# Half-width products for the chunk inverses, and an x product in 64x64 tiles

## The chip, the cores and the metric

The kernel runs on all 8 cores of one Trainium2 chip. Each core takes one half of one of the four sequences, so there is no exchange between cores. The metric is device microseconds of the slowest core.

## The reference, cut to what matters

Two networks follow each other. The first is a gated delta rule over a sequence of 512 tokens with 16 heads of 64 channels; the second a two-layer local attention block. The change touches the delta rule alone:

```python
def step(s, inp):                       # scanned over the tokens, s is 64x64 per head
    qt, kt, vt, at, bt = inp
    s = s * at[..., None]
    u = jnp.einsum('bhd,bhdv->bhv', kt, s)
    s = s + bt[..., None, None] * (kt[..., None] * (vt - u)[..., None, :])
    out = jnp.einsum('bhdv,bhd->bhv', s, qt)
    return (s, out)
```

Around it stand a norm and a short convolution (stage a), the projections of q, k, v and alpha, a norm per head, the output product and a feed-forward part; everything is float32.

## The kernel before, in words

`stage_b` holds the delta rule. It works on head pairs (`b`, 0 to 7) and on chunks of 64 tokens (`s`, 0 to 7). Two chunks lie side by side on the 128 partitions, so a head pair has four columns of chunks (`c`), two row halves (`q`) and two heads (`h`): 16 blocks of 64x64.

For each head pair three things are done.

**Levels.** `level(b, l)` (L427, products at L442) multiplies k and q of neighbouring groups of 2^l tokens. VectorE masks the result into `em` (`take_level`, L853) and scales k and q for the next level (`grow_kq`, L868); GpSimd does the same for `kr` (L1118). Six levels.

**Inverses.** The triangular matrix of each chunk is inverted by doubling. Level 0 is written down directly (`start_tT`, L873, and `start_t`, L878). For levels 1 to 5, `times_t` (L457) multiplies the new part of `em` by the inverse so far (`td`) into the PSUM tile `wk`; ScalarE copies that into `ysb` (`copy_y`, L694); `t_times` (L474) multiplies by the inverse from the left; VectorE subtracts the result from the columns that the level changes (`take_t`, L895) and turns the tile by 32x32 blocks (`turn_t`, L883). `take_t` reads 32 of the 64 columns per chunk, those picked by `halves`: in groups of 2^l, every first group at levels 1 to 4, every second one at level 5. The products compute all 64.

**The chain.** The state `st` passes through the chunks one after the other. `chain_x` (L386) multiplies k and q of chunk `s` by the state, both at once: 128 columns of weights per head, k's 64 in one row half of the output `xo` and q's in the other. `take_x` (L842) subtracts the k part from the values; `chain_u` (L400) applies the inverse; `copy_u` (L690) brings it to SBUF; `chain_s` (L412) makes the change of the state, which `take_s` (L831) adds; `chain_o` (L423) adds the chunk's own part onto q's half of `xo` in PSUM, for chunks 2 to 7. The chunks 0 and 1 give no output of their own. `take_o` (L818) reads `xo` for the output.

A float32 matmul stands in the trace as two weight loads and two matmul instructions, a transpose as one of each.

**Order.** The order on each engine is written out by hand. `step(b)` on TensorE (L556) weaves the levels and inverses of head pair `b` into the chain of head pair `b-1` and the projections of `b+1` (`prep_q`, `prep_k`, `prep_a`, `prep_ssq` at L513 and L520, `prep_v` at L528, `prep_bb` at L537); `turn_k` (L484), `turn_y` (L548) and `project` (L554) end it. `step(b)` on VectorE (L958) and ScalarE (L745) hold their own orders. In step 0 there is no chain. After step 7 the chain of the last head pair runs alone. Engines wait for each other by counting semaphores; the waits stand at the head of each helper. All queues are in order.

Of the kernel before, what the change touches and what calls it, by code (L numbers as in the profile page):

```python
# [8 lines left out]
ALU = mybir.AluOpType  # L9
ACT = mybir.ActivationFunctionType  # L10
AX = mybir.AxisListType

P = 128
# [3 lines left out]
C = 128  # L17
# [4 lines left out]
Q = 64  # L22
LEVELS = 6
NS = T // Q
FIRST = C // Q
SECOND = C // 4
TC = NC * Q
# [28 lines left out]
def view(t, offset, dims, parts=P, part0=0):  # L56

    row = 1
    for s in t.shape[1:]:
        row *= s  # L60
    return bass.AP(tensor=t, offset=part0 * row + offset, ap=[[row, parts]] + [list(d) for d in dims])


def halves(t, offset, n, second, count, outer=None, parts=P, part0=0):

    dims = [[2 * n, count // (2 * n)], [1, n]] if n > 1 else [[2, count // 2]]
    return view(t, offset + (n if second else 0), ([outer] if outer else []) + dims, parts, part0)
# [63 lines left out]
def delta_tiles(nc, ctx):  # L131

    sb = lambda n, s: ctx.enter_context(nc.sbuf_tensor("b_" + n, s, F32))
    ident64 = sb("ident64", [P, Q])
    sqb = sb("sqb", [P, 2, T]); qs = sb("qs", [P, T]); kr2 = [sb(f"kr{i}", [P, T]) for i in range(2)]; al = sb("al", [P, T])
    ka = sb("ka", [P, T])
    kq = [sb(f"kq{i}", [P, 2 * T]) for i in range(3)]
    tot = sb("tot", [P, 2 * T]); totc = [sb(f"totc{i}", [P, NS]) for i in range(2)]

    nrm = sb("nrm", [P, 2, NC, 2]); nre = sb("nre", [P, 2, NC, 2])  # L140
    rn = [sb(f"rn{i}", [P, 2, NC, 2]) for i in range(3)]
    bk = sb("bk", [P, NC, 2]); bk2 = sb("bk2", [P, NC, 2 * DK])
    bv = [sb(f"bv{i}", [P, NC, 2, DK]) for i in range(3)]

    em = sb("em", [P, LEVELS * 4, TC])
    ysb = sb("ysb", [P, 2, TC])
    td = [sb(f"td{i}", [P, 2, TC]) for i in range(2)]
    tT = [sb(f"tT{i}", [P, 2, TC]) for i in range(2)]
    mt = [sb(f"mt{i}", [P, 2, TC]) for i in range(3)]
    kh = [sb(f"kh{i}", [P, NC, P]) for i in range(2)]  # L150

    st = sb("st", [P, DK]); xsb = sb("xsb", [P, 2, DK]); us = sb("us", [P, 2, DK])
    yt = sb("yt", [P, NCF, 2, DK]); ysq = sb("ysq", [P, NCF, 2, DK]); yss = sb("yss", [P, NCF * 2])
    ysd = sb("ysd", [P, NCF * 2]); yr = sb("yr", [P, NCF * 2]); yn = sb("yn", [P, NCF, 2 * DK])
    yT = sb("yT", [P, TF]); qk = sb("qk", [P, T]); qkd = sb("qkd", [P, NCF, 2]); g1 = sb("g1", [P, T])
    return dict(sqb=sqb, qs=qs, kr2=kr2, al=al, ka=ka, kq=kq, tot=tot, totc=totc, nrm=nrm, nre=nre, rn=rn, bk=bk, bk2=bk2, bv=bv,
                em=em, ysb=ysb, td=td, tT=tT, mt=mt, kh=kh, st=st, xsb=xsb, us=us, yt=yt, ysq=ysq, yss=yss, ysd=ysd, yr=yr,
                yn=yn, yT=yT, qk=qk, qkd=qkd, ident64=ident64, g1=g1)
# [136 lines left out]
def stage_b(nc, io, keep, wts, tiles, signals):  # L295

    with ExitStack() as ctx:
        sb = lambda n, s: ctx.enter_context(nc.sbuf_tensor("b_" + n, s, F32))
# [36 lines left out]
        def block_rows(q):  # L335
            return slice(q * Q, (q + 1) * Q)

        def cols(c):

            return slice(c * Q, (c + 1) * Q)  # L340

        def rows(h):
            return slice(h * DK, (h + 1) * DK)

        def e_slot(l, h):
            return 4 * l + 2 * h
# [26 lines left out]
        def _(pe):  # L373

            def chain_x(b, s):

                p, (c, q) = (b - 1) % 3, divmod(s, 2)
                pe.wait_ge(s_done.sem, s_done.at(0, b, s))
                if s == 1:
                    pe.wait_ge(kq_up.sem, kq_up.at(0, b - 1))  # L380
                    pe.wait_ge(o_done.sem, o_done.at(0, b - 1))
                    if b == 1:

                        pe.wait_ge(gate_done, 1)
                for h in range(2):
                    mm = nc.tensor.matmul(xo[:, h, s * Q:(s + 1) * Q], kq[p][rows(h), s * C:(s + 1) * C],  # L386
                                          st[rows(h), :], start=True, stop=True)
                mm.then_inc(x_mm.sem, 1)

            def chain_u(b, s):  # L390
# [56 lines left out]
            def times_t(b, l):  # L447

                pe.wait_ge(lvl_done.sem, lvl_done.at(0, b, l + 1))
                if l == 1:  # L450
                    pe.wait_ge(t_start.sem, t_start.at(0, b))
                else:
                    pe.wait_ge(t_up.sem, t_up.at(0, b, l - 1))
                for c in range(NC):
                    for h, q in ((0, 0), (1, 1), (1, 0), (0, 1)):
                        r = block_rows(q)
                        mm = nc.tensor.matmul(wk[r, h, cols(c)], em[r, e_slot(l, h), cols(c)], td[b % 2][r, h, cols(c)],  # L457
                                              start=True, stop=True)
                mm.then_inc(y_mm.sem, 1)

            def t_times(b, l):

                pe.wait_ge(y_copy.sem, y_copy.at(0, b, l))
                if l == 1:
                    pe.wait_ge(tT_start.sem, tT_start.at(0, b))
                else:
                    pe.wait_ge(tT_up.sem, tT_up.at(0, b, l - 1))
                for c in range(NC):
                    for h, q in ((0, 0), (1, 1), (1, 0), (0, 1)):
                        r = block_rows(q)  # L470
                        y, t = ysb[r, h, cols(c)], tT[b % 2][r, h, cols(c)]
                        if l == LEVELS - 1:
                            y, t = t, y
                        mm = nc.tensor.matmul(wk[r, h, cols(c)], t, y, start=True, stop=True)  # L474
                mm.then_inc(z_mm.sem, 1)

            def turn_k(b):
# [201 lines left out]
        def _(act):  # L679
# [11 lines left out]

            def copy_y(b, l):
                act.wait_ge(y_mm.sem, y_mm.at(0, b, l))
                nc.scalar.activation(ysb[:, :, :], wk[:, :, 0:TC], ACT.Copy).then_inc(y_copy.sem, 1)  # L694

            def rms(b):
                act.wait_ge(y_sum.sem, y_sum.at(0, b))
# [109 lines left out]
        def _(dve):  # L807
# [78 lines left out]
            def take_t(b, l):  # L886

                n, last = 1 << l, l == LEVELS - 1
                dve.wait_ge(z_mm.sem, z_mm.at(0, b, l))
                if last:  # L890
                    dve.wait_ge(tT_up.sem, tT_up.at(0, b))
                elif l == 1:
                    dve.wait_ge(t_start.sem, t_start.at(0, b))
                v = halves((tT if last else td)[b % 2], 0, n, last, TC, [TC, 2])
                nc.vector.tensor_tensor(v, v, halves(wk, 0, n, last, TC, [512, 2]), ALU.subtract).then_inc(t_up.sem, 1)  # L895

            def sum_y(b):
                dve.wait_ge(y_sq.sem, y_sq.at(0, b))
# [137 lines left out]
            dve.wait_ge(beta_done, 1)  # L1036
            for prepare in (norms, scale_v, scale_alpha, start_kq):
                prepare(0)
            dve.wait_ge(wts["m_in"], 16 * wts["m_loads"])
            for b in range(HP):  # L1040
                step(b)
# [904 lines left out]
```

## Time and profile before

| | us |
|---|---|
| median of 3 runs (lowest, highest) | 484.82 (481.9, 485.56) |
| the profiled execution, its own time | 482.11 |
| its span on the slowest core | 480.3 |
| spans of the eight cores | 470.7 to 480.3 |

The profile shows one execution, on its slowest core (core 5). Levels, inverses and chain lie between about 30 and 302 us of the span; stage a comes before and the rest of the first network and the second one after. "Busy" of TensorE counts from the start of a matmul to its end, and matmuls overlap in the pipeline; PEld are its weight loads. The clock in the page's line PEclk and in the windows is the share of full speed that TensorE was granted (1.00 is 2.4 GHz, 0.50 is 1.2 GHz).

### The profile page before, as it was taken

To read this page: it belongs to the slowest core of one execution; us is meant where nothing else is said; L and a number is where in the kernel's file an instruction comes from. 1 tells how busy PE (TensorE), PEld (TensorE's weight loads), DVE (VectorE), ACT (ScalarE), POOL (GpSimd) and SP (SyncE) were. 2 spreads that over 40 slices of the span, in tenths; PEclk is the share of its full clock that TensorE was granted. 3 is DMA by queue.
4 is the path that set the end of the run, shared out by engine and by line. 5 is a ranking of instruction groups with operands and counts; after the bars stand their busy time and mean duration, and the time that the engine had idled before them with its cause. 6 is when DMAs were issued, how large, how long until landed. Compare 5 with 4: busy or idle time off the path is not lost. (4 is left out here: it accounts for less than half of the span.)

```text
span 480.3 us, 14485 instructions; the slowest of 8 cores (470.7 to 480.3 us)
## 1 busy us (share of the span) xinstructions
PE 389.8 (81%) x6155; PEld 302.0 (63%) x6155; DVE 314.3 (65%) x596; ACT 184.5 (38%) x410; POOL 160.8 (33%) x215
## 2 busy tenths in 40 slices
PE   3768898897998988988978868476679978589986
PEld 2347677686686785866868845263357765367764
DVE  4275777868867777687677632446985747975532
ACT  4524242342442434423421211141455743365642
POOL 2346475952932745528336310000310001300000
PEclk9979999999999999999997975577955999656876
DMA  6881000000000000000000000000000000000000
GB/s 171 255 245 45 3 4 3 3 3 3 3 4 3 3 4 2 4 1 4 3 2 4 3 1 1 0 0 1 0 0 1 1 2 0 0 0 1 0 1 16
DMA packets 8083, 9.64 MB, mean 20 GB/s; under 512 B 1066, under 2 KB 6612, under 8 KB 8020
## 3 DMA queue, kind: packets, MB, share of 16 engines
q1 hardware_dynamic: 8020, 8.73, 6.3%
q8 instruction: 49, 0.80, 0.7%
q14 instruction: 14, 0.11, 0.1%
HBM read 8.53 MB, written 0.20 MB: 18 GB/s over the span
## 5 line engine op out<-in xcount | busy, mean ns | idle before, releaser
L694 ACT ACTIVATE b_ysb<-b_wk 128x512 f32<-128x512 f32 x40 | 23.9, 598 | 68.4 <-PE b_wk L457 68.4
L457 PE MATMUL b_wk<-b_td,b_em 64*64 64x64 f32 x1280 | 47.5, 223 | 2.0 <-DVE b_em L853 1.7
L457 PEld LDWEIGHTS b_wk<-b_td,b_em 64*64 64x64 f32 x1280 | 42.4, 137 | 5.2 <-DVE b_em L853 4.1
L1812 POOL TENSOR_TENSOR d_qx<-d_qx,d_qc 128x1024 f32<-128x1024 f32 x6 | 14.1, 2349 | 93.9 <-DVE d_qx L1687 93.9
L690 ACT ACTIVATE b_us<-b_cu 64x128 f32<-64x128 f32 x64 | 17.3, 270 | 69.9 <-PE b_cu L400 69.6
L1104 POOL TENSOR_TENSOR b_mt<-b_mt,b_em 128x192 f32<-128x192 f32 x48 | 38.6, 804 | 14.7 <-DVE b_em L853 14.6
L442 PE MATMUL b_lv<-b_kq,b_kr 64*64 64x64 f32 x1536 | 37.9, 230 | 6.1 <-issue 3.3
L853 DVE TENSOR_TENSOR b_em<-b_lv,w_masks 128x512 f32<-128x512 f32 x48 | 32.6, 680 | 12.7 <-PE b_lv L442 12.2
L474 PE MATMUL b_wk<-b_ysb,b_tT 64*64 64x64 f32 x1024 | 38.1, 221 | 0.0
L442 PEld LDWEIGHTS b_lv<-b_kq,b_kr 64*64 64x64 f32 x1536 | 31.0, 140 | 11.1 <-DVE b_kq L868 5.8
L1118 POOL TENSOR_TENSOR b_kr<-b_kr,b_tot 128x256 f32<-128x256 f32 x40 | 26.8, 671 | 31.7 <-PE b_lv L442 31.6
L1464 PE MATMUL d_pb<-d_kT,d_qT 64*128 64x256 f32 (+1 forms) x96 | 30.6, 509 | 5.7 <-ACT d_kT L1590 5.7
L474 PEld LDWEIGHTS b_wk<-b_ysb,b_tT 64*64 64x64 f32 x1024 | 33.8, 134 | 1.8 <-ACT b_ysb L694 0.8
L868 DVE TENSOR_TENSOR b_kq<-b_kq,b_tot 128x512 f32<-128x512 f32 x40 | 32.0, 799 | 0.2
L831 DVE SCALAR_TENSOR_TENSOR b_st<-b_st,b_totc,b_cu 128x64 f32<-128x64 f32 x48 | 12.9, 269 | 29.1 <-PE b_cu L412 29.1
L400 PE MATMUL b_cu<-b_xsb,b_tT 64*64 64x64 f32 x224 | 25.5, 238 | 6.6 <-DVE b_xsb L842 6.6
L400 PEld LDWEIGHTS b_cu<-b_xsb,b_tT 64*64 64x64 f32 x224 | 18.5, 144 | 18.9 <-DVE b_xsb L842 18.9
L386 PE MATMUL b_xo<-b_st,b_kq 64*128 64x64 f32 x224 | 26.4, 315 | 4.2 <-DVE b_st L831 3.8
L1464 PEld LDWEIGHTS d_pb<-d_kT,d_qT 64*128 64x128 f32 x96 | 22.2, 290 | 11.9 <-ACT d_kT L1590 7.0
L412 PE MATMUL b_cu<-b_us,b_kh 64*64 64x64 f32 x224 | 22.0, 247 | 5.5 <-ACT b_us L690 5.5
L895 DVE TENSOR_TENSOR b_td<-b_td,b_wk 128x256 f32<-128x256 f32 x32 | 13.4, 419 | 19.8 <-PE b_wk L474 19.8
L1489 PE MATMUL d_pb<-d_pT,d_vs 128*64 128x128 f32 x160 | 22.9, 319 | 3.5 <-ACT d_pT L1608 3.5
(233 smaller groups left out, 873.5 us busy)
## 6 DMA issues: line engine op xcount, KB each, us to landing
w_wqkv<-in_wqkv_dram SPq DMA_DIRECT2D x2, 768.0 KB
w_ff<-in_ff_w_dram SPq DMA_DIRECT2D x3, 256.0 KB, 4.3
w_w<-in_w_dram SPq DMA_DIRECT2D x2, 341.0 KB
w_wv<-in_v_w_dram SPq DMA_DIRECT2D x1, 512.0 KB, 6.4
w_wo<-in_out_w_dram SPq DMA_DIRECT2D x1, 512.0 KB, 10.7
w_awo<-in_wo_dram SPq DMA_DIRECT2D x2, 256.0 KB
w_wqka<-in_k_w_dram SPq DMA_DIRECT2D x1, 448.0 KB, 7.6
w_wqka<-in_q_w_dram SPq DMA_DIRECT2D x1, 448.0 KB, 8.5
```

The costliest lines, as they stand in the source:

```text
L386: mm = nc.tensor.matmul(xo[:, h, s * Q:(s + 1) * Q], kq[p][rows(h), s * C:(s + 1) * C], st[rows(h), :], start=True, stop=True)
L400: mm = nc.tensor.matmul(cu[r, h * DK:(h + 1) * DK], tT[p % 2][r, h, cols(c)], rhs, start=True, stop=True)
L442: mm = nc.tensor.matmul(out, kr2[b % 2][rows(h), c * C + q * Q:c * C + (q + 1) * Q], halves(w, c * 2 * C + 3 * q * Q, n, True, Q, [(1 - 2 ...
L457: mm = nc.tensor.matmul(wk[r, h, cols(c)], em[r, e_slot(l, h), cols(c)], td[b % 2][r, h, cols(c)], start=True, stop=True)
L474: mm = nc.tensor.matmul(wk[r, h, cols(c)], t, y, start=True, stop=True)
L694: nc.scalar.activation(ysb[:, :, :], wk[:, :, 0:TC], ACT.Copy).then_inc(y_copy.sem, 1)
L853: nc.vector.tensor_tensor(halves(em, e_slot(l, 0) * TC, n, True, TC, [TC, 4]), view(lv, 0, [[256, 4], [n, 128 // n], [1, n]]), view(masks, ...
L868: nc.vector.tensor_tensor(v, v, first_products(l, n), ALU.mult).then_inc(kq_up.sem, 1)
L1104: nc.gpsimd.tensor_tensor(v, v, halves(em, (e_slot(l, 0) + 1) * TC + Q, n, True, TC - Q, [2 * TC, 2]), ALU.add).then_inc(mt_up.sem, 1)
L1118: nc.gpsimd.tensor_tensor(v, v, second_products(l, n), ALU.mult).then_inc(kr_up.sem, 1)
L1464: mm = nc.tensor.matmul(scores(u)[:, m, :], qT[r, m, tile(c)], kT[r, m, max(c - 1, 0) * C:(c + 1) * C], start=True, stop=True)
L1489: mm = nc.tensor.matmul(pb[e * DK:(e + 1) * DK, PO[c], tile(m)], vs[:, max(c - 1, 0) + lo // C, (2 * m + e) * DK:(2 * m + e + 1) * DK], pT ...
```

## The change

`times_t` moves only the 32 columns per chunk that the level changes, and `t_times` only those 32. Both write them side by side, so `ysb` and what `copy_y` reads have half the size. At level 5 the operands of `t_times` are swapped, as before: the stationary one is now the 32 columns of `ysb` and the moving one the second 32 columns of `tT`. Its result has only 32 rows per half and goes to another part of `wk`; the other 32 rows there are zero, by a memset once ahead of the loop, and `take_t` reads them along.

`chain_x` makes its product as four 64x64 tiles (head and row half of the output) where there were two of 64x128. For `s` = 1 only the row half of k is computed. From `s` = 3 on it waits for `chain_o` of the link before.

```diff
-    ysb = sb("ysb", [P, 2, TC])
+    ysb = sb("ysb", [P, 2, TC // 2])
@@ chain_x
-                for h in range(2):
-                    mm = nc.tensor.matmul(xo[:, h, s * Q:(s + 1) * Q], kq[p][rows(h), s * C:(s + 1) * C],
-                                          st[rows(h), :], start=True, stop=True)
+                if s > FIRST:
+                    pe.wait_ge(o_mm.sem, o_mm.at(0, b, s - FIRST))
+                for h, j in ((0, 0), (1, 1), (1, 0), (0, 1)):
+                    if j == q or s >= FIRST:
+                        mm = nc.tensor.matmul(xo[block_rows(j), h, s * Q:(s + 1) * Q], kq[p][rows(h), s * C + j * Q:s * C + (j + 1) * Q],
+                                              st[rows(h), :], start=True, stop=True)
@@ times_t
-                        mm = nc.tensor.matmul(wk[r, h, cols(c)], em[r, e_slot(l, h), cols(c)], td[b % 2][r, h, cols(c)],
-                                              start=True, stop=True)
+                        mm = nc.tensor.matmul(wk[r, h, c * SECOND:(c + 1) * SECOND], em[r, e_slot(l, h), cols(c)],
+                                              halves(td[b % 2], h * TC + c * Q, 1 << l, False, Q, None, Q, q * Q), start=True, stop=True)
@@ t_times
-                        y, t = ysb[r, h, cols(c)], tT[b % 2][r, h, cols(c)]
+                        y, t, at = ysb[r, h, c * SECOND:(c + 1) * SECOND], tT[b % 2][r, h, cols(c)], c * SECOND
                         if l == LEVELS - 1:
-                            y, t = t, y
-                        mm = nc.tensor.matmul(wk[r, h, cols(c)], t, y, start=True, stop=True)
+
+                            y, t, at, r = tT[b % 2][r, h, c * Q + SECOND:(c + 1) * Q], y, TC + at, slice(q * Q, q * Q + SECOND)
+                        mm = nc.tensor.matmul(wk[r, h, at:at + SECOND], t, y, start=True, stop=True)
@@ copy_y
-                nc.scalar.activation(ysb[:, :, :], wk[:, :, 0:TC], ACT.Copy).then_inc(y_copy.sem, 1)
+                nc.scalar.activation(ysb[:, :, :], wk[:, :, 0:TC // 2], ACT.Copy).then_inc(y_copy.sem, 1)
@@ take_t
-                nc.vector.tensor_tensor(v, v, halves(wk, 0, n, last, TC, [512, 2]), ALU.subtract).then_inc(t_up.sem, 1)
+                nc.vector.tensor_tensor(v, v, view(wk, TC if last else 0, [[512, 2], [n, TC // (2 * n)], [1, n]]), ALU.subtract).then_inc(t_up.sem, 1)
@@ vector, ahead of the loop over head pairs
+            dve.wait_ge(k_read.sem, k_read.at(0, 0))
+            dve.wait_ge(q_read.sem, q_read.at(0, 0))
+            nc.vector.memset(wk[:, :, TC:TC + TC // 2], 0.0)
```

## Rows read from the trace of the kernel before

**Rows 1.** The page: busy time of the engines, and two of its 40-slice lines.

```profile
PE 389.8 (81%) x6155; PEld 302.0 (63%) x6155; DVE 314.3 (65%) x596; ACT 184.5 (38%) x410; POOL 160.8 (33%) x215
...
PEclk9979999999999999999997975577955999656876
```

**Rows 2.** Windows of core 5: a stretch, its length, busy time per engine, clock.

```profile
217.00:249.00 32.00, 28.25 (x692) 23.19 (x691) 24.07 (x50) 11.89 (x25) 16.34 (x22) 1.00 0.01 4
249.00:278.00 29.00, 24.77 (x635) 21.66 (x634) 20.33 (x42) 6.32 (x16) 15.66 (x21) 0.88 0.01 3
278.00:301.50 23.50, 17.44 (x116) 12.11 (x114) 5.98 (x20) 3.17 (x10) 0.83 (x1) 0.58 0.01 1
```

**Rows 3.** TensorE's timeline, core 5: start, length in us, line, tile, shape, count.

```profile
223.53 0.68 PE L442 MATMUL b_lv<-b_kq,b_kr 64*64 64x64 f32 x26
224.15 0.44 PE L386 MATMUL b_xo<-b_st,b_kq 64*128 64x64 f32 x4
224.51 1.15 PE L474 MATMUL b_wk<-b_ysb,b_tT 64*64 64x64 f32 x32
...
225.97 0.69 PE L442 MATMUL b_lv<-b_kq,b_kr 64*64 64x64 f32 x32
226.49 0.29 PE L412 MATMUL b_cu<-b_us,b_kh 64*64 64x64 f32 x4
226.62 0.22 PE L423 MATMUL b_xo<-b_us,b_mt 64*64 64x64 f32 x1
...
233.39 0.98 PE L513 MATMUL b_pj<-w_columns,b_sqb 128*64 128x2 f32 x28
...
239.99 0.44 PE L386 MATMUL b_xo<-b_st,b_kq 64*128 64x64 f32 x4 [0.53 <-DVE b_st L831]
```

**Rows 4.** VectorE's timeline of the same step.

```profile
223.79 0.28 DVE L831 SCALAR_TENSOR_TENSOR b_st<-b_st,b_totc,b_cu 128x64 f32<-128x64 f32 x1 [0.58 <-PE b_cu L412]
...
225.24 0.68 DVE L868 TENSOR_TENSOR b_kq<-b_kq,b_tot 128x512 f32<-128x512 f32 x1
...
241.56 0.42 DVE L895 TENSOR_TENSOR b_td<-b_td,b_wk 128x256 f32<-128x256 f32 x1 [0.47 <-PE b_wk L474]
...
245.02 0.29 DVE L842 TENSOR_TENSOR b_xsb<-b_bv,b_xo 64x128 f32<-64x128 f32 x1 [0.48 <-PE b_xo L386]
```

**Rows 5.** ScalarE's timeline of the same step.

```profile
227.82 0.60 ACT L694 ACTIVATE b_ysb<-b_wk 128x512 f32<-128x512 f32 x1 [1.62 <-PE b_wk L457]
...
230.44 0.27 ACT L690 ACTIVATE b_us<-b_cu 64x128 f32<-64x128 f32 x1
...
245.49 0.49 ACT L705 ACTIVATE b_yT<-b_pj 128x384 f32<-128x384 f32 x1 [0.24 <-PE b_pj L548]
```

**Rows 6.** TensorE's timeline, a level block at half clock.

```profile
251.43 1.13 PE L442 MATMUL b_lv<-b_kq,b_kr 64*64 64x64 f32 x32 [0.65 <-DVE b_kq L868]
```

**Rows 7.** TensorE's timeline, the last t_times of step 0.

```profile
56.28 1.15 PE L474 MATMUL b_wk<-b_tT,b_ysb 64*64 64x64 f32 x32 [0.70 <-ACT b_ysb L694]
```

**Rows 8.** Timeline of the bare chain after the last step.

```profile
298.97 0.48 PE L412 MATMUL b_cu<-b_us,b_kh 64*64 64x64 f32 x4 [0.36 <-ACT b_us L690]
...
299.25 0.63 PE L423 MATMUL b_xo<-b_us,b_mt 64*64 64x64 f32 x4
...
299.83 0.69 PE L386 MATMUL b_xo<-b_st,b_kq 64*128 64x64 f32 x4
```

**Rows 9.** Windows of cores 2 (three lines) and 4 (two lines), as rows 2.

```profile
120.30:153.90 33.60, 29.86 (x691) 24.37 (x691) 24.05 (x50) 11.89 (x25) 16.34 (x22) 0.95 0.01 3
143.50:146.90 3.40, 2.00 (x43) 1.83 (x44) 2.93 (x8) 0.27 (x1) 1.82 (x2) 1.00 0.02 5
146.90:150.30 3.40, 3.40 (x49) 2.83 (x48) 1.09 (x3) 0.56 (x1) 0.00 (x0) 0.50 0.00 0
...
118.10:151.80 33.70, 29.93 (x691) 24.47 (x692) 24.07 (x50) 11.89 (x25) 16.35 (x22) 0.95 0.01 3
248.40:277.30 28.90, 23.95 (x633) 20.93 (x633) 20.30 (x42) 6.33 (x16) 15.43 (x21) 0.94 0.01 3
```

## The prediction

> **What bounds the kernel now.** I read the page first: TensorE is busy for 81% of the span, VectorE for 65%, and TensorE's clock digit is 9 from the fourth slice to the twenty-first [rows 1]. Then the windows by step. One step of the head-pair loop (from one turn of k to the next) takes 32.0 to 32.2 us at clock 1.00, the last, without projections, 29.1; 23.5 us of bare chain follow [rows 2]. Everything after 302 us is untouched by the change. Then TensorE's own timeline of one step, where a row with no idle time in brackets began as soon as TensorE was free, and a row with a bracket waited for the engine named [rows 3]. Last VectorE's and ScalarE's timelines, for what those waits hang on [rows 4, 5]. The picture: TensorE sets the end in most of a step, VectorE in its first third.
>
> **What a small product costs.** A level block (32 instructions, four 64x64 tiles) lasts 0.69 us; less the 0.22 of its last instruction that is 15 ns each, or four per 59 ns. A `t_times` block has the same 32 instructions with 64 columns, but only the two tiles on the diagonal, and lasts 1.15 us: 30 ns each, two per 60 ns. So each tile takes one instruction in 58 to 60 ns. The question is whether the 64 moving columns or the 64 columns of weights take that time. The row that answers is the product for the norms: 28 instructions on two column tiles, 64 columns of weights, *two* moving columns, 0.98 us; less 0.20, 29 ns each, again two per 58 ns [rows 3]. At two moving columns the pace is the same, so the weight load sets it. At half clock everything doubles, loads included: a level block takes 1.13 us [rows 6].
>
> **The change, part by part.**
>
> *Moving 32 instead of 64 columns in `times_t` and `t_times`.* Levels 1 to 4 keep 64 weight columns, so the pace stays 60 ns a pair and their blocks gain nothing but the tail of their last instruction: 0.22 us at 64 columns, 0.20 at two [rows 3], so up to 0.02 each, 0.1 us a step. At the last level of `t_times` the stationary operand is now `ysb`, 32 columns wide. No row shows such weights; between no change and half the pace lies 0 to 0.45 us, less a drain on the way into and out of another tile shape (below, 0.25). I take 0.2 in step 0, where nothing covers it, and 0 elsewhere: `take_t` of level 5 stands in VectorE's queue behind `start_kq` and `take_o`.
>
> *`copy_y` from 512 to 256 elements.* 0.60 us at 512, 0.49 at 384 [rows 5], so about 0.38 at 256: 0.22 saved. In steps with a chain TensorE has other work meanwhile, but in step 0 the last `t_times` stood idle 0.70 us for it [rows 7]: 0.2 us once. The same copy stands before the sigmoid of `read_a` in level 2 (227.82) [rows 5]; there 0.2 reaches `copy_u` (used below).
>
> *The x product.* `chain_x` is 4 instructions in 64x128 shape between blocks in 64x64 shape. Level 2's last instruction starts at 223.99 (223.53+0.68-0.22), x starts at 224.15, the next block at 224.51, and that block's first pair is followed 0.05 us late: 0.57 us of TensorE. Where no shape changes, `chain_s` follows a level block after 0.05 and its four instructions on two tiles take 0.13 to the next block (226.49 to 226.62) [rows 3]. Eight instructions on four tiles at the level pace are 0.12 plus 0.05: 0.17. So 0.40 us saved where both neighbours are 64x64, about 0.25 where one is 128x128 (x1, x3, x7 before `prep_k`, `prep_a`, `turn_y`). For s=1 only half is computed. All seven: 3x0.4 + 0.3 (x6) + 3x0.25 = 2.2 us of TensorE per step. How much reaches the end:
> - x1, x2: nothing. VectorE works without a gap from level 0 on, and its first idle time, 0.58 before `take_s` at 223.79, ends with a product queued behind `times_t`, whose pace stays; level 3 then waits for `grow_kq` at 225.24 [rows 4].
> - x3: `copy_u` of this link (230.44, no idle time before it) stands behind the table load and the sigmoid [rows 5], so 0.2, which the shorter copy allows.
> - x4: 0.4 gained in front of `times_t` 3, of which `chain_u` 4, bound by VectorE's sequence of turn, level and x, lets 0.2 pass. x5: nothing, `take_t` comes before `take_x` in VectorE's queue.
> - x6: released by VectorE, but `t_times` 4 follows it directly (239.99) and `take_t` at 241.56 waited for it [rows 3, 4]: 0.3. x7: `take_x` at 245.02 waited for x: 0.2.
> Sum 0.9 us a step, plus the 0.1 of tails; ends 0.5 and 2.2. Seven steps: 7.0 us.
>
> *The bare chain.* Clock 0.58 in the mean [rows 2]. x takes 0.69 at half clock, `chain_s` on two tiles 0.48 [rows 8]: 0.2 less per link. But x now waits for `chain_o` of the link before: that ends at 299.88 and x began at 299.83 [rows 8]; with the 0.05 from release to start it begins 0.1 later. Net 0.1 per link, seven links: 0.7 us.
>
> *At no cost:* the added wait inside steps (16 or more products lie between `chain_o` and x; at step 7 before x6 the state comes later anyway); the zeroing of 128 columns in two banks (256 elements, as `take_t`'s 0.42 us [rows 4]), just before VectorE has to wait for level 0; `take_t` (same element count, contiguous in PSUM instead of strided); strided moving reads (level blocks read so already). Uncovered, the zeroing would cost its 0.4 us once.
>
> Gain with the clock as it was: 7.0 + 0.7 + 0.4 (step 0) = 8.1 us.
>
> *The clock.* This is what speaks against the change. On cores 0, 2, 3, 4 and 7 one of the six steps with projections took 33.6 to 33.7 instead of 32.2 us, at mean clock 0.95 (cores 2 and 4 stand for the five) [rows 9]: the price of one fall of 3.4 us is 1.45 us. Core 2 shows what came before: from 143.5 to 146.9 matmuls were busy 2.00 of 3.4 us at clock 1.00, then followed 3.4 us at 0.50, half speed (1.2 of 2.4 GHz) [rows 9]. That place is the gap before `prep_bb`, which waits for `scale_v`, the thinnest of the step. The gap's neighbours are `t_times` 4 and `times_t` 5; the change keeps their length but halves what streams in them. A second place has the same trait: the norm products with two moving columns (0.98 us, and those of q times k behind them) between `times_t` 3 and `t_times` 3. TensorE thus keeps its busy time, but of the 16 blocks of 32 instructions in a step (6 levels, 10 of `times_t` and `t_times`) 10 stream half as many columns. That streaming and not occupancy counts, no row here shows outright. The Trainium skill (TensorE: Matmul & The Clock Gate, "Part 1: The HAM clock gate") says that the chip throttles this clock by default and only recent activity releases it; by that rule a change that thins the array's work is at risk, and the fall after the thin place on core 2 agrees with it. I take a fall at each of the two places in two steps of three: 1.3 per step. How long each lasts is open: the blocks that brought the clock back after 3.4 us were these same ones, so I take 6.8. The second half costs less than the first where VectorE sets the pace: step 7 took 29.1 us with 6.8 us cold on core 5 and 28.9 with clock 0.94, half as long cold, on core 4 [rows 2, 9]. So 1.45+0.7 = 2.15 us each, 2.8 a step, 19.6 in seven, and one in step 0: about 21.5. Ends: 0, and 45 (most of each step at half clock, at 1.45 per 3.4 us).
>
> Sum: -8.1 + 21.5 = +13.4 on the profiled execution's 482.1, which is 2.7 below the median of the runs shown (484.8). Against the median, **498 us**.
>
> **Rivals.**
> 1. *The clock holds* (0.27). Then the 8.1 us stay: 476 to 477. For it: only five falls in those 48 steps now; matmul busy time hardly changes. Against: all five at one place, which gets thinner. It decides at one fall every second step: 0.5x2.15 is the step's gain.
> 2. *The moving columns set the pace* (0.08). Sixteen pairs at about 33 instead of 60 ns save 0.4 us per block, 4 us of TensorE a step, of which VectorE lets some 2 pass: 14 us more, 463. Against it stands the two-column product at the same pace [rows 3]. [...]
> 3. *Half clock for most of the loop* (0.12). Once down, the thinned blocks don't bring it back before the projections of the next step: up to 45 us lost, 515 to 525.
> 4. *Falls and gain cancel* (0.08): three or four falls per core, 481 to 488.
> My forecast, 1 to 2 falls per step with its prices: 0.45, own range 488 to 512.
>
> **Numbers.** The range leaves out rivals 2 and 3 (0.20): 474 to 513. About 1% (5 us) is what a measurement can tell from no change. Faster by over 1% (under 480): rival 2 and most of rival 1: 0.31. Within: rival 4 and edges: 0.14. Slower: 0.55.
>
> **What would show it.** In the profile after: `t_times` blocks of levels 1 to 4 still 1.1 us at full clock (right) or 0.7 (rival 2). L386's successor as 64*64, eight instructions in 0.35 us, and no 0.2 us gap after it. `copy_y` at 0.38. The granted clock in slices 4 to 20: several 7s and 8s (forecast), 9 throughout (rival 1), mostly 5 to 7 (rival 3). A step without a fall should take 31.2 us. Wrong would be a clean step of over 32 or under 30 us, or falls elsewhere than around `prep_bb` and the norm products.

## The result, and the profile after

The changed kernel takes **519.3 us** (median of four runs, 512.0 to 528.5) where the kernel before takes 484.5 beside it: ratio **1.061** [1.055, 1.067]. Every ratio here and below is of fast runs alone (two of the four here, so it is lower than the quotient of the medians); where a kernel had too few of them, its median is given. The profiled execution took 513.5 us against 482.1 before: 31.4 us more. The forecast was 498, with a range of 474 to 513. That half clock would cost more than the work saves came out as forecast; how much it would cost did not.

The page, utilization by engine and in 40 slices:

```profile
PE 426.8 (83%) x6347; PEld 330.6 (65%) x6347; DVE 315.1 (62%) x597; ACT 176.7 (35%) x410; POOL 159.6 (31%) x215
...
PEclk9958589695697685785799555555995699965997
```

TensorE was busy 389.8 us before [rows 1] and is 426.8 now. Where the digits of slices 4 to 21 were nines they lie between 5 and 9, mostly 5 to 8. Whatever the change removed, half clock gave back with interest.

First a step in which the clock held (core 7, the fourth), and the one after it. Windows; after the length come the busy time of PE, PEld, DVE, ACT and POOL, the clock, the DMA share and GB/s:

```profile
160.60:191.70 31.10, 26.92 (x716) 21.83 (x717) 24.11 (x50) 10.94 (x25) 16.35 (x22) 1.00 0.01 4
191.70:228.40 36.70, 33.25 (x716) 27.04 (x716) 24.37 (x50) 10.94 (x25) 16.34 (x22) 0.77 0.01 2
```

The first took 31.10 us where such a step took 32.2 before [rows 2]; the second, with the same instructions, 36.7 at mean clock 0.77. TensorE's timeline of the good step shows the parts that the forecast priced:

```profile
168.24 0.35 PE L389 MATMUL b_xo<-b_st,b_kq 64*64 64x64 f32 x8
168.41 1.08 PE L478 MATMUL b_wk<-b_ysb,b_tT 64*64 64x32 f32 x32
```

and the page's costliest groups `copy_y`:

```profile
L698 ACT ACTIVATE b_ysb<-b_wk 128x256 f32<-128x256 f32 x40 | 15.3, 383 | 77.0 <-PE b_wk L460 76.9
```

The x product lasts 0.35 us and the next block follows 0.17 after its start, `t_times` still takes 1.08 us, `copy_y` 0.383. So far the forecast holds to 0.1 us.

Now the fall in the bad step. Four windows of core 7, from the norm products on:

```profile
204.90:208.30 3.40, 2.99 (x103) 2.70 (x100) 2.61 (x6) 1.14 (x3) 1.43 (x3) 1.00 0.02 5
208.30:211.70 3.40, 3.17 (x121) 3.01 (x123) 1.18 (x5) 1.99 (x5) 1.57 (x3) 0.99 0.02 5
211.70:215.10 3.40, 3.40 (x48) 3.28 (x49) 3.27 (x9) 0.66 (x2) 1.32 (x4) 0.50 0.00 0
...
228.80:232.20 3.40, 3.40 (x42) 2.11 (x40) 1.43 (x2) 0.87 (x2) 1.56 (x2) 0.51 0.02 5
```

In the 3.4 us before the fall TensorE was busy for 3.17. Then the clock is at 0.50 (1.2 of 2.4 GHz) and stays there for 20.5 us, to 232.1, which is 3.7 us into the next step, where its transposes and projections stand. Blocks at that clock look so:

```profile
216.44 1.86 PE L478 MATMUL b_wk<-b_ysb,b_tT 64*64 64x32 f32 x32
229.39 1.13 PE L445 MATMUL b_lv<-b_kq,b_kr 64*64 64x64 f32 x32
```

Over the eight cores there are 48 steps that have projections. In them the clock fell 38 times (5 before): 24 times 18 to 22 us after `turn_k`, behind the norm products, and 14 times 27 to 29 us after it, behind the gap before `prep_bb`. The 14 lasted 10.2 or 13.7 us. Of the 24 one lasted 3.4 us, nineteen 17.1 to 23.9, and four 99.0: those went on through the last step and the bare chain. On average a core spends 119.0 us of the seven steps at half clock (7.7 before), and the seven steps take 248.7 us (221.4 before). With step 0's part of 4.0 us and 0.6 in the bare chain that is 31.9 us to the end of the stage in the mean of the cores. Behind the stage, where nothing was changed, the mean core is 2.4 us faster than before, mostly since cores 4 and 5 of the kernel before took 6 us longer there than the others. So the mean span grew by 29.5 us, and that of the slowest core by 31.4 (480.3 to 511.7).

### The profile page after: what moved, and what is told of

The parts are those of the page before. It is cut to its first block and busy times, and to the rows that moved or that the text cites. A ratio compares the mean times of both kernels' runs of the same rounds, so it can differ in the third digit from the quotient of the medians.

```text
span 511.7 us, 14911 instructions; the slowest of 8 cores (493.7 to 511.7 us)
## 1 busy us (share of the span) xinstructions
PE 426.8 (83%) x6347; PEld 330.6 (65%) x6347; DVE 315.1 (62%) x597; ACT 176.7 (35%) x410; POOL 159.6 (31%) x215
## 5 line engine op out<-in xcount | busy, mean ns | idle before, releaser
L460 PE MATMUL b_wk<-b_td,b_em 64*64 64x32 f32 x1280 | 58.1, 244 | 1.3 <-DVE b_em L857 0.8
L460 PEld LDWEIGHTS b_wk<-b_td,b_em 64*64 64x64 f32 x1280 | 54.0, 164 | 4.0 <-DVE b_em L857 3.3
L445 PE MATMUL b_lv<-b_kq,b_kr 64*64 64x64 f32 x1536 | 47.2, 262 | 3.8 <-DVE b_kq L872 1.9
L445 PEld LDWEIGHTS b_lv<-b_kq,b_kr 64*64 64x64 f32 x1536 | 40.1, 168 | 8.6 <-issue 4.4
L478 PE MATMUL b_wk<-b_ysb,b_tT 64*64 64x32 f32 x1024 | 44.6, 240 | 0.0
L478 PEld LDWEIGHTS b_wk<-b_ysb,b_tT 64*64 64x64 f32 x1024 | 41.8, 160 | 1.1 <-ACT b_ysb L698 0.8
L698 ACT ACTIVATE b_ysb<-b_wk 128x256 f32<-128x256 f32 x40 | 15.3, 383 | 77.0 <-PE b_wk L460 76.9
L1125 POOL TENSOR_TENSOR b_kr<-b_kr,b_tot 128x256 f32<-128x256 f32 x40 | 26.9, 673 | 39.1 <-PE b_lv L445 39.1
L403 PE MATMUL b_cu<-b_xsb,b_tT 64*64 64x64 f32 x224 | 30.6, 271 | 7.5 <-DVE b_xsb L846 6.9
L872 DVE TENSOR_TENSOR b_kq<-b_kq,b_tot 128x512 f32<-128x512 f32 x40 | 31.4, 786 | 0.2
L1125 POOL TENSOR_TENSOR b_kr<-b_kr,b_al 128x256 f32<-128x256 f32 x8 | 6.7, 840 | 78.1 <-PE b_lv L445 78.1
L389 PE MATMUL b_xo<-b_st,b_kq 64*64 64x64 f32 x416 | 27.0, 282 | 2.9 <-DVE b_st L835 1.8
## 6 DMA issues: line engine op xcount, KB each, us to landing
w_wv<-in_v_w_dram SPq DMA_DIRECT2D x1, 512.0 KB, 5.6
w_wo<-in_out_w_dram SPq DMA_DIRECT2D x1, 512.0 KB, 10.2
```

The lines of the kernel that those rows point to most:

```text
L389: mm = nc.tensor.matmul(xo[block_rows(j), h, s * Q:(s + 1) * Q], kq[p][rows(h), s * C + j * Q:s * C + (j + 1) * Q], st[rows(h), :], start= ...
L403: mm = nc.tensor.matmul(cu[r, h * DK:(h + 1) * DK], tT[p % 2][r, h, cols(c)], rhs, start=True, stop=True)
L445: mm = nc.tensor.matmul(out, kr2[b % 2][rows(h), c * C + q * Q:c * C + (q + 1) * Q], halves(w, c * 2 * C + 3 * q * Q, n, True, Q, [(1 - 2 ...
L460: mm = nc.tensor.matmul(wk[r, h, c * SECOND:(c + 1) * SECOND], em[r, e_slot(l, h), cols(c)], halves(td[b % 2], h * TC + c * Q, 1 << l, Fal ...
L478: mm = nc.tensor.matmul(wk[r, h, at:at + SECOND], t, y, start=True, stop=True)
L872: nc.vector.tensor_tensor(v, v, first_products(l, n), ALU.mult).then_inc(kq_up.sem, 1)
```

## Experiments

In the table, *falls* are those in the 48 steps with projections, *cold* is the time at half clock per core in the seven steps, *clean step* the usual (median) length of a step without any; of the changed kernel there are only three such steps in two executions. All three come from one profiled execution per run.

| run | ratio to before | falls | cold, us | clean step, us |
|---|---|---|---|---|
| before | 1 | 5 | 7.7 | 32.19 |
| changed, first and again | 1.061, 1.077 | 38, 40 | 119, 120 | 31.10 |
| x_split_again | 0.982 [0.978, 0.986] | 0 | 6.4 | 31.39 |
| narrow | 1.177 [1.171, 1.183] | 32 | 213 | none |
| twice_both | 0.984 [0.980, 0.989] | 1 | 6.4 | 31.35 |
| twice_times_t | 0.995 [0.991, 0.999] | 17 | 17 | 31.12 |
| twice_t_times | 1.004 [1.001, 1.007] | 19 | 18 | 31.30 |
| twice_thin | 0.986 [0.982, 0.990] | 1 | 14 | 31.15 |
| twice_rest | 1.026 [1.019, 1.032] | 42 | 41 | 31.29 |
| filler | 1.070 [1.063, 1.077] | 15 | 38 | 33.87 |
| best | 0.984 [0.978, 0.989] | 0 | 5.5 | 31.17 |
| best_last | 0.983 [0.977, 0.988] | 0 | 0.9 | 31.17 |

**The two parts alone.** `x_split` is the kernel before with the new `chain_x`; `narrow` the changed kernel with the old one:

```
-                for h in range(2):
-                    mm = nc.tensor.matmul(xo[:, h, ...], kq[p][rows(h), s * C:(s + 1) * C], st[rows(h), :], ...)
+                if s > FIRST:
+                    pe.wait_ge(o_mm.sem, o_mm.at(0, b, s - FIRST))
+                for h, j in ((0, 0), (1, 1), (1, 0), (0, 1)):
+                    if j == q or s >= FIRST:
+                        mm = nc.tensor.matmul(xo[block_rows(j), h, ...], kq[p][rows(h), s * C + j * Q:...], st[rows(h), :], ...)
```

> The kernel before with only the x product split into 64x64 tiles (with its added wait); the products of the inverses keep 64 moving columns. Theory A (the time lost by the change is lost to TensorE's clock, and the clock falls because the products of the inverses stream half as many columns): the clock stays as in the kernel before, five or so cold stretches of 3.4 us, and the x product brings its predicted 8 us: ratio to before 0.982 to 0.987. Rival B (the split x product, or the wait it adds, is what costs): ratio over 1.03, granted clock about 0.75, as in the changed kernel. Rival C (any shift in the order of the work can start the falls, whichever part makes it): ratio anywhere between 0.99 and 1.04, with some long cold stretches.

> The changed kernel with the x product as it was (64x128 tiles, no added wait); the narrow products, the short copy_y and the short take_t stay. Theory A: as slow as the changed kernel or slower by what the x split brings at half clock, ratio 1.06 to 1.08, granted clock 0.74 to 0.80. Rival B: ratio 0.98 to 1.01, clock as before.

`x_split` measured 0.985 [0.981, 0.989], and the second time

> The x product's split alone, once more, for a profile of a run at the ordinary clock (that of the first time was not) and for the comparison with the runs beside it. Theory A: ratio 0.982 to 0.987, steps of 31.1 to 31.5 us where the kernel before has 32.2, at most one cold stretch in the six steps of a core, the bare chain 0.4 to 0.8 us shorter. Rival: the step is not shortened and the gain lies in step 0 or behind the loop.

0.982 [0.978, 0.986]. Its seven steps take 214.6 us (221.4 before), no fall in 48 steps. That is theory A for this part; rivals B and C are out. `narrow` measured 1.177: the narrow products lose alone, and far more than theory A said (1.06 to 1.08). Its steps show why; one window is a whole step (core 0, from one `turn_k` to the next):

```profile
142.60:191.90 49.30, 47.82 (x692) 39.20 (x692) 24.27 (x50) 10.92 (x25) 16.26 (x22) 0.50 0.01 2
```

Whole steps at half clock, 49.3 us long, with projections in them that no longer bring the clock back. In the changed kernel no step with projections was cold throughout.

**Columns moved twice.** The test of streaming against occupancy. Each narrow product moves its 32 columns twice, the second copy going to columns that nobody reads:

```
-                        mm = nc.tensor.matmul(wk[r, h, at:at + SECOND], t, y, ...)
+                        y = view(*y, [[0, 2], [1, SECOND]], Q, q * Q)
+                        out = view(wk, h * 512 + at, [[TC // 2, 2], [1, SECOND]], ...)
+                        mm = nc.tensor.matmul(out, t, y, ...)
```

> The changed kernel, but each of the narrow products in times_t and t_times moves its 32 columns twice (64 in all), the second copy of the result going to 128 unused columns of the bank. Instructions, weight loads, waits, copy_y and take_t are those of the changed kernel; only what streams through the array is as much as before. Theory A (streaming counts): the clock holds as in the kernel before, ratio 0.98 to 0.99, a step without a cold stretch 31.1 to 31.3 us. Rival D (the occupancy or the waits of the changed kernel count, not what streams): the clock falls as in the changed kernel, ratio 1.04 to 1.07.

> As the one before, but only times_t moves its columns twice; t_times streams 32. Half of the thinning. Theory A with a gradual effect: ratio 1.00 to 1.04, granted clock 0.79 to 0.85, cold stretches shorter or fewer than in the changed kernel. Theory A with an edge: as twice_both (0.98 to 0.99) or as the changed kernel (1.05 to 1.07). Rival D: as the changed kernel.

> The mirror of the run with times_t doubled: now t_times moves its 32 columns twice and times_t once. Theory A, gradual (half of the thinning costs a part): ratio 0.99 to 1.02, short cold stretches. If t_times were the half that matters: 0.98 to 0.99; if times_t were it: 1.02 to 1.06.

With both halves doubled the ratio is 0.984, with one fall in 48 steps. The place that fell on core 7 of the changed kernel looks so in `twice_both` (windows, same core, same step, same distance from `turn_k`):

```profile
199.50:202.90 3.40, 3.21 (x122) 3.04 (x120) 1.18 (x4) 1.99 (x5) 1.57 (x3) 1.00 0.00 0
202.90:206.30 3.40, 2.98 (x67) 2.72 (x68) 3.23 (x10) 0.66 (x2) 1.28 (x4) 1.00 0.02 5
```

3.21 us busy with 122 matmuls, against 3.17 and 121 in the changed kernel: the same work to the engine, but one keeps the clock and the other drops to half of it. Over a whole clean step (median of those from the second to the sixth) occupancy tells no more: TensorE is busy 26.9 us of 31.1 in the changed kernel, 27.4 of 31.4 in `twice_both`, and 27.0 of 31.4 in `x_split_again`, the lowest share of the three and no fall in 48 steps. The page's group of `t_times` in `twice_both`:

```profile
L483 PE MATMUL b_wk<-b_ysb,b_tT 64*64 64x64 f32 x1024 | 39.7, 226 | 0.4 <-issue 0.4
```

and in the changed kernel:

```profile
L478 PE MATMUL b_wk<-b_ysb,b_tT 64*64 64x32 f32 x1024 | 44.6, 240 | 0.0
```

With twice the columns it is busy 39.7 us instead of 44.6, because nearly all of it runs at full clock. Rival D is out. With one half doubled the effect is gradual: 17 and 19 falls, all but three of them of 3.4 or 6.8 us, ratios 0.995 and 1.004. The first is a little better than the 1.00 to 1.04 expected of a gradual effect, the second lies in its span.

**Where a fall starts, and what lets it last.** The same doubling, in four of ten blocks beside the two thin places, and in the other six:

```
times_t:  twice = l in (3, 5)        # twice_thin;  twice_rest: l not in (3, 5)
t_times:  twice = l in (3, 4)        # twice_thin;  twice_rest: l not in (3, 4)
```

> Columns moved twice only in the four blocks beside the two thin places of a step (times_t and t_times of level 3 beside the norm products; t_times 4 and times_t 5 beside the gap before prep_bb); the other six blocks stream 32 columns. Theory A1 (a fall is decided at the thin places): the clock holds, at most one cold stretch in the six steps of a core, ratio 0.980 to 0.988. Rival A2 (what counts is the mean over the whole step, in which only 4 of 10 blocks are thick): as with times_t doubled alone or worse, ratio 1.00 to 1.04, several cold stretches per core.

> The complement: the four blocks beside the thin places stream 32 columns, the six others 64. It tells what starts a fall from what lets it last. Theory A1 with the length set by the blocks that follow: falls at the same two places (20 and 28 us after turn_k) in 4 to 5 of 6 steps, as in the changed kernel, but each over after 3.4 to 7 us where it was 14 to 24: ratio 0.99 to 1.02. Rival (the length is set by the time until the next step's projections, whatever the blocks between): stretches still 14 to 24 us, ratio 1.04 to 1.06. Rival A2 (mean over the step, 6 of 10 blocks thick): few falls, ratio 0.98 to 1.00.

`twice_thin`: one fall in 48 steps, six of ten blocks still narrow, and TensorE busy 27.0 of 31.15 us in a clean step, the share of the changed kernel. A fall is decided at those two places (A1); the mean over the step (A2) is out. But in its last step, where the fall comes 2 to 7 us after `turn_k`, as it did before, the clock stayed down for 13.7 to 20.5 us on five cores (core 2, its last step):

```profile
242.10:275.20 33.10, 28.00 (x647) 25.29 (x637) 21.00 (x42) 5.25 (x17) 15.30 (x21) 0.69 0.01 2
```

`twice_rest` is the mirror: 42 falls, more than in the changed kernel, at the same two places (17 to 21 and 26 to 30 us after `turn_k`), but 36 of them over after 3.4 or 6.8 us. One of them, in three windows of core 0:

```profile
135.60:139.00 3.40, 3.40 (x108) 3.18 (x107) 1.36 (x4) 2.37 (x6) 2.02 (x4) 1.00 0.03 7
139.00:142.40 3.40, 3.40 (x87) 3.40 (x80) 3.08 (x8) 0.27 (x1) 1.15 (x3) 0.50 0.02 5
142.40:145.80 3.40, 2.74 (x59) 2.41 (x55) 2.89 (x7) 0.65 (x2) 1.82 (x2) 1.00 0.00 0
```

TensorE was busy for all of the 3.4 us before this fall. So the two questions have two answers: **the blocks at the thin place decide whether the clock falls, the blocks after it how long it stays down.** The ratio, 1.026, is a little above the 0.99 to 1.02 expected, and it rests on two runs. The other six stretches, 13.7 to 23.9 us long, all lie on cores 4 to 7, whose spans in this execution are 479.8 to 489.3 us against 470.8 to 476.9 of cores 0 to 3; on cores 0 to 3 all 19 falls were over after 3.4 or 6.8 us. Why the other cores kept longer ones stays open.

**Why the narrow products alone lose three times as much.** The x split in links 1 to 3 only, and in links 4 to 7 only, the rest as before; and the changed kernel on the same chip:

```
                if s <= 3:     # narrow_x_early;  narrow_x_late: s > 3
                    ... split x product, as in the changed kernel
                else:
                    ... x product of the kernel before
```

> Why the narrow products alone (1.177) lose three times what they lose with the x split (1.061). Narrow products with x split in the links 1 to 3 of each step alone, those beside the projections of q, k and a; links 4 to 7 as before. Theory E (the old x product keeps the clock from coming back at the projections, being slow there at half clock): as the changed kernel, ratio 1.05 to 1.08. Rival F (the old x product makes the falls and lengthens every cold step wherever it stands): between the two by share, ratio 1.09 to 1.14. If links 4 to 7 alone matter: 1.15 to 1.18.

> The complement of the run with the x split in links 1 to 3: narrow products, split x in links 4 to 7 alone, the old x product in links 1 to 3 beside the projections. Theory E (the old x product beside the projections keeps the clock from coming back): whole steps at half clock as with the narrow products alone, ratio 1.13 to 1.17. Rival F (each unsplit x makes cold steps longer and the clock's falls more frequent, wherever it stands): ratio 1.08 to 1.13, cold stretches of 24 to 30 us in nearly every step, few whole steps cold.

> The changed kernel unaltered, on the chip on which the three others run, so that they are compared with it at the same place: ratio 1.05 to 1.07 as the first time. Rival: what its cold stretches cost differs from chip to chip by more than the interval (1.03 to 1.10).

The changed kernel measured 1.077 [1.071, 1.083] there, a little over what was expected of it. `narrow_x_late` measured 1.134 [1.129, 1.139], `narrow_x_early` a median of 558.9 us (536.7 to 572.1) beside 479.4 before, about 1.17 and undecided to some per cent. Theory E's 1.05 to 1.08 for it is out all the same. In the profiles, whole steps with projections at half clock occur with the old x product in the early links (eight of 48 in `narrow_x_late`, sixteen in `narrow`), and never with it in the late ones. One of the eight, core 2:

```profile
94.90:142.20 47.30, 45.82 (x708) 37.80 (x709) 25.00 (x51) 10.88 (x25) 16.47 (x22) 0.50 0.01 2
```

That is theory E's mechanism; how the old x product keeps the clock down there is not shown. But with the old x in the late links there were 48 falls in the 48 steps, mostly of 17 to 27 us, and 47.3 against 49.4 us for a cold step shows that each unsplit x costs more at half clock too, which is F's. Both are at work; their shares stay open. In the sum of cold time per core, the two splits together take 213 us down to 119, late alone to 142, early alone to 164.

**Other work in the thin places.** The changed kernel, and matmuls whose result nobody reads:

```
 prep_ssq:  + nc.tensor.matmul(pj[:, :], ident, hT[:, 0, :], ...)             # filler_small: 128 columns
 prep_bb:   + pe.wait_ge(lvl_done.sem, lvl_done.at(0, b, LEVELS))
            + three such, 512 columns, into lv, ahead of its waits            # filler_small: one, 384 columns
```

> The changed kernel with all its narrow products, and matmuls whose result nobody reads (128x128 weights, 512 columns) at the two thin places of a step: one before the norm products, three in the gap before prep_bb. The columns come from other work than the products of the inverses. Theory A1 (a fall is decided at the thin places by what streams there): few falls, ratio 0.985 to 1.00 (the fillers cost up to 0.5 us a step where no gap covers them). Rival (it is the products of the inverses themselves, or their share of the whole step): cold stretches in most steps, ratio 1.02 to 1.06.

> The kernel with matmuls of no use at the two thin places, with fewer columns: one of 128 columns before the norm products (0.25 us by the first filler run, in which 512 columns took 0.97), one of 384 before prep_bb's wait (0.73 us in a gap of 0.85). In that run the falls at the gap were gone in all 48 steps, those at the norm products were one or two per core instead of three. Theory A1: the falls at the gap (27 to 29 us after turn_k) stay away, those at the norm products (19 to 21) come as in the changed kernel; a clean step 31.3 to 31.7; ratio 1.02 to 1.05. Rival (so few columns change nothing): falls at both places, 1.06 to 1.08.

In both, the falls at the gap before `prep_bb` are gone in all 48 steps (14 in the changed kernel). At the norm products 15 are left with 512 columns of filler (24 before it), and 31 with 128. So other work at a thin place helps too, place by place, though at the second place not enough of it. These fillers fill idle time and move columns at once, so they don't tell the two apart; the doubled columns above do. The time came out otherwise than expected: 1.070, because a clean step is 33.87 us; one matmul of 512 columns in this type is two instructions of 0.48 us each, four times what I had taken for it. `filler_small` has clean steps of 31.5 us, and a median of 515.9 beside 478.9, a ratio near 1.08 where 1.02 to 1.05 was expected: with the falls at the gap gone, those at the norm products, up to 30.7 and three times 99 us long, made about the same loss.

**Can both be had?** `best` is `twice_both` with `t_times` doubled at levels 3 and 4 alone; `best_warm`, `best_warm_small` and `best_last` add fillers to the last step (in place of the projections it lacks), the first two also to the bare chain after x and after u.

> Both halves put together: the x split, the short copy_y, times_t with its columns twice throughout, t_times twice at levels 3 and 4 alone. Steps without a cold stretch took 31.35 us with both doubled and 31.15 with the changed kernel's narrow t_times, so this one should take 31.15 and keep the clock: ratio 0.978 to 0.983, about 1.5 us under the run with both doubled. Rival: falls as with times_t doubled alone (0.995).

> The kernel of the run 'best' with matmuls whose result nobody reads (128x128 weights, 512 columns): two each in place of the q and k projections that the last step lacks, and two each after x and after u in the bare chain. Theory A: the clock holds in step 7 and in the chain (1.00 instead of 0.5 for 37 us); a last step of 27.2 to 27.8 instead of 28.1 us, and the chain from turn_k 7 to its end 29.5 to 30 instead of 31: 1.5 to 3 us less than 'best', ratio 0.972 to 0.978. Rival: the added matmuls stand in front of the chain's products (0.43 us twice per link at full clock against 0.4 us of idle time) and cost what the clock gives: ratio as 'best' or up to 3 us more.

> The run 'best' with matmuls of no use sized to the idle time: in the first try the two of 512 columns took 1.9 us in a place with 0.4 us of idle time, 14 us in the chain. Now one of 160 columns (0.3 us) after x and after u in the bare chain, one of 256 (0.5 us) in place of each projection that the last step lacks. Theory A: clock 1.00 in most of the chain, which ends 0.8 to 1.5 us sooner: ratio 0.978 to 0.982. Rival (too few columns to hold the clock, which then makes them twice as long): clock 0.5 in the chain and 1 to 3 us lost against 'best'.

> The run 'best' with the two 256-column matmuls of no use in the last step alone, in place of the q and k projections that it lacks; none in the bare chain. In the run before, with both, the last step took 27.1 to 28.4 us (27.8 to 28.6 in 'best'), with a cold stretch of 3.4 us on five cores of eight instead of 3.4 to 6.8 on all, while the chain behind it lost 4.4 us to its own fillers, still at half clock. Without those the chain should take its 30.7 to 31.3 us again: 0.5 to 1 us less than 'best', ratio 0.979 to 0.984. Rival: half a microsecond of useless work is paid in full where the clock would have been back anyway, ratio as 'best' or 0.5 us more.

`best` measured 0.984, just over the 0.978 to 0.983 expected, `best_warm` 1.013 [1.009, 1.017] and `best_warm_small` 0.993 [0.990, 0.995], both well over, and `best_last` 0.983, as expected. TensorE's timeline in the bare chain, first of `best_warm` (core 5), then of `best_warm_small` (core 3):

```profile
286.24 0.34 PE L389 MATMUL b_xo<-b_st,b_kq 64*64 64x64 f32 x8 [0.15 <-DVE b_st L851]
286.51 1.98 PE L567 MATMUL b_lv<-hT,ident 128*128 128x512 f32 x4
288.43 0.44 PE L403 MATMUL b_cu<-b_xsb,b_tT 64*64 64x64 f32 x4
```

```profile
280.75 0.49 PE L389 MATMUL b_xo<-b_st,b_kq 64*64 64x64 f32 x8
281.17 0.90 PE L567 MATMUL b_lv<-hT,ident 128*128 128x160 f32 x2
282.00 0.69 PE L403 MATMUL b_cu<-b_xsb,b_tT 64*64 64x64 f32 x4
```

In `best_warm` the clock held through the chain, but for 3.4 us on three of the eight cores (a window of core 5):

```profile
285.00:315.00 30.00, 27.75 (x151) 12.58 (x149) 5.75 (x16) 2.37 (x7) 0.00 (x0) 1.00 0.00 1
```

But the two of 512 columns cost 1.9 us in a place with 0.4 us of idle time: the chain takes 40.3 us in the mean of the cores instead of 25.1. One of 160 columns did not hold the clock (x takes 0.49 us, its time at half clock) and lasts 0.90 us there, more than its gap: the chain is 4.6 us longer than in `best`. The chain is better left cold. In the last step alone the fillers do what they should (core 2, `best` and then `best_last`):

```profile
241.70:269.70 28.00, 23.01 (x658) 20.08 (x658) 20.27 (x42) 5.38 (x16) 15.67 (x21) 0.88 0.01 3
```

```profile
242.80:270.00 27.20, 22.60 (x662) 18.99 (x663) 20.17 (x42) 5.36 (x16) 15.48 (x21) 1.00 0.01 3
```

0.7 us in the mean of the eight cores, too little for the runs to tell from `best`. The fastest version that is also the simplest is the x split alone, 471.0 us, 0.982: it beats both kernels, and nothing added to it can be told from it.

## Why the prediction was wrong

By its own steps:

- **Small products.** Right for levels 1 to 4, where the weights stay 64 columns wide: 1.08 us measured for 1.1 forecast, with 32 moving columns or 64. The last `t_times`, whose weights are 32 columns wide, was put at no gain outside step 0. In the changed kernel (core 7) and in `twice_both` (core 7) it lasts

```profile
188.76 0.70 PE L478 MATMUL b_wk<-b_tT,b_ysb 64*32 64x32 f32 x32
179.89 1.08 PE L483 MATMUL b_wk<-b_tT,b_ysb 64*32 64x64 f32 x32
```

  So 64 moving columns hold a product to the same pace as 64 columns of weights do, and only with both at 32 is the block short. Rival 2 is right for this one block, and most of the 0.25 us by which a clean step is shorter without the doubling (31.10 to 31.35) comes from it: with the columns doubled in `times_t` alone the step takes 31.12, in `t_times` alone 31.30. Nor does everything double at half clock, as the prediction read rows 6: a level block takes 1.13 us for 0.69, a `t_times` block 1.86 for 1.08.
- **The x product.** Right: 0.9 us a step forecast, 0.8 measured (32.19 to 31.39 with the split alone). Seven steps are 6.8 us shorter for a forecast of 6.3, and about 0.4 of that is 1.3 us less at half clock.
- **The bare chain.** Forecast 0.7 us, links gain nothing. TensorE's timeline of `x_split_again` (core 5):

```profile
276.35 0.63 PE L426 MATMUL b_xo<-b_us,b_mt 64*64 64x64 f32 x4
277.13 0.49 PE L389 MATMUL b_xo<-b_st,b_kq 64*64 64x64 f32 x8
278.03 0.68 PE L403 MATMUL b_cu<-b_xsb,b_tT 64*64 64x64 f32 x4 [0.40 <-DVE b_xsb L845]
```

  and of the kernel before (core 5), the same link:

```profile
284.56 0.63 PE L423 MATMUL b_xo<-b_us,b_mt 64*64 64x64 f32 x4
285.15 0.69 PE L386 MATMUL b_xo<-b_st,b_kq 64*128 64x64 f32 x4
286.24 0.69 PE L400 MATMUL b_cu<-b_xsb,b_tT 64*64 64x64 f32 x4 [0.39 <-DVE b_xsb L842]
```

  From x to u it is 0.90 us instead of 1.09, but x begins 0.78 after `chain_o` instead of 0.59: the new wait costs 0.19, not the 0.1 taken, and the link gains nothing. The whole chain takes 24.8 us there in the mean of the cores instead of 25.3, with 1.1 us less of it at half clock.
- **Step 0.** Forecast -0.4 for the work and +2.15 for a fall; 4.0 us slower. On seven cores a stretch of 17.1 or 20.5 us began late in it, on core 1 one of 41 us earlier. With the columns doubled throughout it is 0.6 us shorter than before.
- **The places.** Right, all 38 falls lie at the two named.
- **The price of cold time.** 2.15 us per 6.8, so 0.32 us each. Measured: the loop of the changed kernel is 34.1 us longer than that of `x_split_again` and 112.6 us more of it is cold: 0.30 us each, or 0.32 when the 0.3 us that a clean step of it is shorter is counted. Right. The Trainium skill (TensorE: Matmul & The Clock Gate, "HAM oscillation — how this bites in real kernels") counts half of the throttled time as lost; here it is 0.30 to 0.32 of it. That VectorE's own pace covers the rest, as the prediction took it, fits but is not shown.
- **How many, and how long.** This step failed, in the length of a fall. It took 1.3 falls a step of 6.8 us each: 8.8 us cold a step. There were fewer, 0.8 a step, but most lasted 10.2 to 23.9 us and four 99.0; with the last step's own cold time that makes 17 us a step. The reason given was that the blocks which had brought the clock back after 3.4 us in the kernel before "were these same ones, so I take 6.8". They are the same instructions, but the change halves what they stream, and I applied the thinning to the fall and not to the recovery. `twice_rest` and `twice_thin` show that the recovery depends on it. Rival 3 had the sentence that happened, the clock not coming back before the next step's projections, and the price that fits, 515 to 525; it was given 0.12.

By the range, the term was short by a factor of two: 21.5 us forecast for the clock, and about 39 taken (31.4 net, and some 8 that the work saves where the clock holds, by the 0.984 of `best`). The five stretches of the kernel before showed what 3.4 us cold cost. They could not show how long a stretch lasts where the work is thinner; both ends of that were open, and the upper one, 45 us, deserved more than 0.12.

The same page of the Trainium skill ("Part 1: The HAM clock gate") has the chip set this clock by how busy TensorE has recently been. The trace does not bear that out if busy means occupied: after 3.17 us busy of 3.40 the clock fell, in `twice_rest` after 3.40 of 3.40, in `twice_both` with 3.21 of 3.40 it held, and what differed was the columns moved per product.

## What to carry to other kernels

Moving fewer columns per product saves next to nothing where the weight load sets the pace, and it may take TensorE's clock with it: read the granted clock of the stretch, and ask for every edit that thins the array's work both where the clock could fall and which blocks would bring it back. If a product has to be narrow, moving its columns twice into unused PSUM costs next to nothing while the load sets the pace (0.25 us in a step of 31 here, most of it in the one block where it does not), and it is enough to do so beside the thin places, if the rest recovers. Two edits that come together should be priced together: the x split is worth 8 us alone and about 50 beside the narrow products (564.8 us against 517.1 and 519.3).

## What the runs showed of the hardware

- A busy TensorE can lose its clock: 121 matmuls, 3.17 of 3.40 us busy, then 0.50 (`twice_rest`: 3.40 of 3.40, then 0.50); at the same place with 64 instead of 32 columns, 122 matmuls and 3.21 us busy, it keeps 1.00.
- 32 float32 instructions on two tiles take 1.08 us with 64 columns of weights and 32 moving, or with 32 and 64; with 32 and 32 they take 0.70.
- Holding the clock and getting it back are two matters: `twice_thin` holds it through 47 of 48 steps, but after the fall in its last step five cores stay down for 13.7 to 20.5 us, where with all columns doubled it is 3.4 or 6.8.
- One edit off the inverses, the shape of the x product, moved the narrow kernel from 1.177 to about 1.07, by way of cold time (213 to 119 us per core).
- A float32 matmul of 512 columns with 128x128 weights is recorded as two, of some 0.48 us each at full clock.
